# Two-layer adaptive-norm transformer: masking and the order of work in layer 0 attention

**Trace summary.** How to read it: one execution, slowest core, us unless ns; L and a number is a source line. 1 busy time by engine, 2 the same in 40 slices (tenths; PEclk the granted TensorE clock), 3 DMA queues, 4 the chain that set the end, 5 groups by cost and what they waited for, 6 DMA issues and landing times.

```text
span 2942.8 us, 70987 instructions
## 1 busy us (share of the span) xinstructions
PE 2462.4 (84%) x22569; PEld 1825.4 (62%) x22569; DVE 2223.3 (76%) x5869; ACT 1631.6 (55%) x4985; POOL 1508.1 (51%) x1916
## 2 busy tenths in 40 slices
PE   3688888898888988989889888898888888888887
PEld 2467665676655756667566666567665676656766
DVE  7787777877677786877868768787776877778776
ACT  3674447735476364763648535574456735477353
POOL 2583337723486244862458424684346833377233
PEclk6899999999999998999999999999989999999998
DMA  6100100001000100001000010000100001000010
GB/s 239 56 5 9 48 5 13 5 20 37 17 2 5 30 27 17 1 9 30 23 17 5 5 35 18 17 5 5 46 7 16 5 9 48 5 13 5 20 37 9
DMA packets 60842, 68.08 MB, mean 23 GB/s; under 512 B 6505, under 2 KB 53226, under 8 KB 60043
## 3 DMA queue, kind: packets, MB, share of 16 engines
q1 hardware_dynamic: 60430, 63.07, 6.9%
HBM read 46.20 MB, written 16.85 MB: 21 GB/s over the span
## 4 chain that ended last, share of the span: by engine, by line
PE 32%; issue 22%; DVE 22%; POOL 13%; ACT 6%; DVEq 1%; POOLq 1%; ACTq 0%
PE banks L721 7%; PE banks L723 7%; PE banks L722 7%; POOL arena L1237 5%; POOL farena L1291 4%; PE banks L776 2%; PE banks L955 2%; DVE small L1441 2%; POOL arena L1253 2%; ACT arena L1118 2%; DVE xs L1325 1%; DVE arena L1335 1%; DVE arena L1360 1%; DVE mcols L1448 1%; ACT arena L1101 1%
## 5 line engine op out<-in xcount | busy, mean ns | idle before, releaser
L1291 POOL TENSOR_TENSOR farena<-farena 128x256 f16<-128x256 f32 x352 | 237.0, 676 | 554.7 <-ACT farena L1184 554.7
L1282 POOL TENSOR_TENSOR arena<-arena 128x1024 f16<-128x1024 f32 x128 | 272.6, 2129 | 340.6 <-ACT arena L1134 340.6
L1237 POOL TENSOR_SCALAR arena<-arena,small 128x128 f32<-128x128 f32 (+1 forms) x512 | 393.7, 781 | 101.1 <-DVE small L1375 101.1
L721 PE MATMUL banks<-hth,whi 128*128 128x256 f16 x1536 | 429.2, 279 | 3.3 <-DVE farena L1415 3.3
L722 PE MATMUL banks<-htl,whi 128*128 128x256 f16 x1536 | 429.7, 280 | 0.0
L723 PE MATMUL banks<-hth,wlo 128*128 128x256 f16 x1536 | 429.4, 280 | 0.0
L1175 ACT ACTIVATE farena<-banks 128x256 f32<-128x256 f32 x352 | 134.2, 381 | 426.6 <-PE banks L723 360.6
L1127 ACT ACTIVATE arena<-banks 128x1536 f32<-128x1536 f32 x128 | 185.6, 1450 | 213.8 <-PE banks L963 213.7
L1253 POOL TENSOR_TENSOR arena<-arena 128x384 f32<-128x384 f32 x258 | 258.8, 1003 | 49.6 <-DVE arena L1348 49.4
L1118 ACT ACTIVATE arena<-arena,small 128x128 f32<-128x128 f32 (+1 forms) x512 | 277.2, 555 | 0.0
L1413 DVE SCALAR_TENSOR_TENSOR farena<-farena,banks 128x256 f32<-128x256 f32 x352 | 146.7, 417 | 150.7 <-ACT farena L1175 147.6
(11 more groups left out here) (223 smaller groups left out, 8095.6 us busy)
## 6 DMA issues: line engine op xcount, KB each, us to landing
arena<-in_wall_dram SPq DMA_DIRECT2D x16, 730.0 KB, 6.3
gate<-gates_dram SPq DMA_DIRECT2D x32, 256.0 KB, 3.3
stacks<-vl SPq DMA_DIRECT2D x48, 128.0 KB, 2.4
qst<-stacks SPq DMA_DIRECT2D x128, 48.0 KB
kst<-stacks SPq DMA_DIRECT2D x128, 48.0 KB
xin<-in_x_dram SPq DMA_DIRECT2D x18, 256.0 KB, 2.6
stacks<-q1h SPq DMA_DIRECT2D x32, 128.0 KB, 2.4
out_dram<-xs SPq DMA_DIRECT2D x16, 256.0 KB, 2.2
```

Source lines behind the costliest of these rows:

```text
L721: nc.tensor.matmul(dst, lhs[0], rhs[0], start=start, stop=False, skip_group_check=skip)
L1237: nc.gpsimd.tensor_scalar(a, a, ri0[:, y, 2 * t + k:2 * t + k + 1], None, ALU.mult).then_inc(p_norm.handle, 1)
L1282: nc.gpsimd.tensor_tensor(p1l[:, y, 0:1024], p1[:, y, 0:1024], p1h[:, y, 0:1024], ALU.subtract).then_inc(lo_pool.handle, 1)
L1291: nc.gpsimd.tensor_tensor(fl[:, z, :], fa[:, z, :], fh[:, z, :], ALU.subtract)\
```

**Timings so far.**

| | before |
|---|---|
| time, median of 3 runs | 2937.44 us (2934.74 to 2943.38) |
| time of the profiled execution | 2944.64 us |
| its span | 2942.8 us |
| PE busy | 2462.4 us (84%) |
| DVE busy | 2223.3 us (76%) |
| ACT busy | 1631.6 us (55%) |
| POOL busy | 1508.1 us (51%) |
| mean granted TensorE clock | 0.949 |
| chain that ended last, by engine | PE 32%, issue 22%, DVE 22%, POOL 13%, ACT 6% |

**Task.**

```python
q = apply_rope(rms_norm(einsum('btd,ndh->btnh', x, q_kernel), q_norm_scale))
k = apply_rope(rms_norm(einsum('bsd,kdh->bskh', x, k_kernel), k_norm_scale))
mask = (j <= i) & (i - j < 128)
logits = einsum('btkgh,bskh->bkgts', q * scale, k)
logits = where(mask, logits, finfo.min)
probs = softmax(logits)
enc = einsum('bkgts,bskh->btkgh', probs, v)
out = einsum('btnh,nhd->btd', enc, out_kernel)
```

**Modification.**

- The mask, rounded to bfloat16, is kept in `near`. TensorE multiplies it by the identity into the bank of the scores (one matmul for a block, the mask broadcast over both heads), and the products of queries and keys accumulate on top.
- VectorE takes the maxima of both heads with one reduction per block, and no longer writes masked scores to SBUF.
- ScalarE's exponentials read the scores in PSUM. So the scores of a unit wait for the exponentials of the unit before, block by block (`s_exp`), where they waited for the maxima (`s_max`).
- The product with the values (`encode`) of a unit and the split of its result move from step u-3 to step u-4. On TensorE the transposes of the probabilities move: block 0 from the head of the step to behind the first projection, block 1 from ahead of the second projection to the end of the step.
- On ScalarE the middle stages (`MID_AT0`) come ahead of the exponentials of block 1, where they came behind them.
- The float32 mask lies in the space of the low weights during the prologue, and one more small DMA loads it.

```diff
@@ -179,6 +179,7 @@
         idh = sb("idh", [P, P], F16)
         idb = sb("idb", [P, P], BF16)
         tri = sb("tri", [P, 2, P], BF16)
+        near = sb("near", [P, T], BF16)
         ctt = sb("ctt", [P, 2, T], F16)
         small = sb("small", [P, 260], F32)
         NARENA = 24 * 256
...
@@ -287,6 +286,8 @@
         gtmp = wlo[0:B, 18688:18688 + 2 * 4 * D].bitcast(F32)
         edge = wlo[0:1, 25000:25000 + 16 * T].rearrange("p (r n) -> p r n", r=16)
         ramp = wlo[0:1, 29100:29100 + 6 * T].bitcast(F32).rearrange("p (r n) -> p r n", r=3)
+        mask0 = wlo[:, 15200:15968].bitcast(F32)
+        causal = mask0[:, 0:P]
         bhi = wlo[32:34, 20736:20736 + NB]
         blo = wlo[32:34, 20736 + NB:20736 + 2 * NB]
 
...
@@ -448,10 +450,11 @@
                 link(nc.vector.tensor_scalar(ramp[:, 2, :], ramp[:, 0, :], -1.0, None, ALU.mult))
                 nc.vector.tensor_tensor(edge[:, 6, :], ramp[:, 2, :], edge[:, 5, :], ALU.subtract)\
                     .then_inc(edge_ready, 1)
-                dve.wait_ge(ld_con, 48)
+                dve.wait_ge(ld_con, 64)
                 nc.vector.tensor_copy(idh[:, :], ident)
                 nc.vector.tensor_copy(idb[:, :], ident)
                 nc.vector.tensor_copy(tri[:, 0, :], causal)
+                nc.vector.tensor_copy(near[:, :], mask0[:, P:3 * P])
                 dve.wait_ge(tri_mm, 1)
                 nc.vector.tensor_copy(tri[:, 1, :], bank[3][:, 0:P])
 
...
@@ -530,7 +533,7 @@
         qk_rstd = signal("qk_rstd", 2 * U0)
         k_norm = signal("k_norm", 2 * U0)
         s_mm = signal("s_mm", 2 * U0)
-        s_max = signal("s_max", 4 * U0)
+        s_max = signal("s_max", 2 * U0)
         s_shift = signal("s_shift", U0)
         s_exp = signal("s_exp", 4 * U0)
         p_recip = signal("p_recip", 2 * U0)
...
@@ -780,16 +783,19 @@
                 def scores(e):
 
                     wait(misc_free, MISC[("t1", e, 1)])
-                    wait(s_max, 4 * e)
                     y = e % 2
-                    for k in range(2):
-                        last = mm3(bank[3][:, k * P:(k + 1) * P], (qkh[:, y, k, 0:P], qkl[:, y, k, 0:P]),
-                                   (qkh[:, y, 2, 0:P], qkl[:, y, 2, 0:P]), True, True)
-                    last.then_inc(s_mm.handle, 1)
-                    for k in range(2):
-                        last = mm3(bank[4][:, k * T:(k + 1) * T], (qkh[:, y, k, P:T], qkl[:, y, k, P:T]),
-                                   (qkh[:, y, 2, :], qkl[:, y, 2, :]), True, True)
-                    last.then_inc(s_mm.handle, 1)
+                    for t in range(TT):
+
+                        wait(s_exp, 4 * e - 2 + 2 * t)
+                        n = (t + 1) * P
+                        mask = near[:, T - n:T].unsqueeze(1)
+                        nc.tensor.matmul(bank[3 + t][:, 0:2 * n].rearrange("p (k n) -> p k n", k=2), idb[:, :],
+                                         mask.to_broadcast([P, 2, n]), start=True, stop=False, skip_group_check=True)
+                        q = slice(t * P, (t + 1) * P)
+                        for k in range(2):
+                            last = mm3(bank[3 + t][:, k * n:(k + 1) * n], (qkh[:, y, k, q], qkl[:, y, k, q]),
+                                       (qkh[:, y, 2, 0:n], qkl[:, y, 2, 0:n]), False, True, skip=True)
+                        last.then_inc(s_mm.handle, 1)
 
                 def project(e):
 
...
@@ -821,18 +827,18 @@
                     last.then_inc(enc_mm.handle, 1)
 
                 def at0(u):
-                    if 0 <= u - 3 < U0:
-                        p_turn(u - 3, 0)
                     if 0 <= u - 2 < U0:
                         scores(u - 2)
                     if 0 <= u - 1 < U0:
                         qk_turn(u - 1, 0)
+                    if 0 <= u - 4 < U0:
+                        encode(u - 4)
                     if 0 < u < U0:
                         qkv(u, 0)
+                    if 0 <= u - 3 < U0:
+                        p_turn(u - 3, 0)
                     if 0 <= u - 1 < U0:
                         qk_turn(u - 1, 1)
-                    if 0 <= u - 3 < U0:
-                        p_turn(u - 3, 1)
                     if 0 < u < U0:
                         qkv(u, 1)
                     if 0 <= u - 4 < U0:
...
@@ -840,7 +846,7 @@
                     for item in MID_AT0.get(u, []):
                         stage(item)
                     if 0 <= u - 3 < U0:
-                        encode(u - 3)
+                        p_turn(u - 3, 1)
 
                 def ff(f, v):
                     J, wg, wu, wd = ff_dims(f)
...
@@ -874,7 +880,7 @@
                             if j == 0:
                                 wait(misc_free, MISC[("ct", s)])
                             if v < 2:
-                                wait(s_max, 4 * U0)
+                                wait(s_exp, 4 * U0)
                             else:
                                 wait(ce_read, v - 1)
                             nc.tensor.matmul(bank[3 + v % 2][:, 0:T], rows_[:, j * P:(j + 1) * P], ctt[:, s, :],
...
@@ -1114,10 +1120,15 @@
                     if t == 0:
                         wait(s_shift, e + 1)
                     for k in range(2):
-                        a = smx[:, y, k, t * P:t * P + (t + 1) * P]
-                        nc.scalar.activation(a, a, ACT.Exp, bias=nb0[:, y, 2 * t + k:2 * t + k + 1],
+                        n = (t + 1) * P
+                        nc.scalar.activation(smx[:, y, k, t * P:t * P + n], bank[3 + t][:, k * n:(k + 1) * n], ACT.Exp, bias=nb0[:, y, 2 * t + k:2 * t + k + 1],
                                              scale=rs0[:, e % 4, 3 * t + k:3 * t + k + 1],
                                              accum_out=sm0[:, y, 2 * t + k:2 * t + k + 1]).then_inc(s_exp.handle, 1)
+
+                def enc_high(e):
+                    wait(enc_mm, e + 1)
+                    nc.scalar.activation(ench[:, :, :, :].rearrange("p t k n -> p (t k n)"), bank[6][:, :],
+                                         ACT.Copy).then_inc(enc_hi.handle, 1)
 
                 def exps1(w):
 
...
@@ -1139,30 +1150,28 @@
                         u = item[1]
                         if 0 <= u - 1 < U0:
                             key_norm(u - 1, 0)
-                        if 0 <= u - 3 < U0:
-                            p_hi(u - 3, 0)
                         if 0 <= u - 1 < U0:
                             qk_hi(u - 1, 0)
                         if 0 <= u - 1 < U0:
                             key_norm(u - 1, 1)
+                        if 0 <= u - 4 < U0:
+                            enc_high(u - 4)
                         if 0 < u < U0:
                             stats(u, 0)
                         if 0 <= u - 3 < U0:
-                            p_hi(u - 3, 1)
+                            p_hi(u - 3, 0)
                         if 0 <= u - 1 < U0:
                             qk_hi(u - 1, 1)
                         if 0 <= u - 2 < U0:
                             exps(u - 2, 0)
                         if 0 < u < U0:
                             stats(u, 1)
+                        for mid in MID_AT0.get(u, []):
+                            stage(mid)
                         if 0 <= u - 2 < U0:
                             exps(u - 2, 1)
-                        for mid in MID_AT0.get(u, []):
-                            stage(mid)
                         if 0 <= u - 3 < U0:
-                            wait(enc_mm, u - 2)
-                            nc.scalar.activation(ench[:, :, :, :].rearrange("p t k n -> p (t k n)"), bank[6][:, :],
-                                                 ACT.Copy).then_inc(enc_hi.handle, 1)
+                            p_hi(u - 3, 1)
                     elif kind == "first":
                         for t in range(TT):
                             stats(U0, t)
...
@@ -1356,12 +1365,10 @@
                         wait(s_mm, 2 * e + t + 1)
                         dve.sem_inc(passed_dve, 1)
                         n = (t + 1) * P
-                        for k in range(2):
-                            nc.vector.tensor_tensor_reduce(
-                                out=smx[:, y, k, t * P:t * P + n], in0=bank[3 + t][:, k * n:(k + 1) * n],
-                                in1=mask0[:, t * P:t * P + n], scale=1.0, scalar=-3e38, op0=ALU.add,
-                                op1=ALU.max, accum_out=mx0[:, y, 2 * t + k:2 * t + k + 1]).then_inc(s_max.handle, 1)
-                    wait(s_max, 4 * (e + 1))
+                        nc.vector.tensor_reduce(mx0[:, y, 2 * t:2 * t + 2],
+                                                bank[3 + t][:, 0:2 * n].rearrange("p (k n) -> p k n", k=2),
+                                                AX.X, ALU.max).then_inc(s_max.handle, 1)
+                    wait(s_max, 2 * (e + 1))
                     wait(qk_rstd, 2 * (e + 1))
                     nc.vector.scalar_tensor_tensor(
                         out=nb0[:, y, :].rearrange("p (t k) -> p t k", t=TT),
```

(24 more changed lines are left out.)

**Forecast.** The prediction took a loop of ScalarE (4.85 us) and TensorE (3.75 us) to set the steady step: 8.6 us less about 0.25, so 8.35 against 8.32. With about 15 us for middle stages it forecast 2950 us, range 2895 to 2990.

**Effect.** The edit cost 0.8% of the run time.

The changed kernel took 2960.72 us (median of 4 runs, 2957.59 to 2965.43) against 2939.68 us for the kernel before on the same chips: a ratio of 1.008, 95% interval 1.0066 to 1.0095. It is slower by 21 us. Its profiled execution has a span of 2957.4 us, 14.6 us more than that of before, at a mean granted clock of 0.952 (0.949 before).

A forecast was written before the change was run, and what follows sets the result against it.

The forecast's parts named there:

- slower more likely than faster: Whole kernel: chance 0.46 of slower, 0.36 of faster, 0.18 of within 0.3%.
- The steady step hardly moves: Steady attention step: claimed 8.35 us after the change, against 8.32 us before.
- a new ring: Block 1's scores wait for its previous exponentials: ScalarE 4.85 us plus TensorE 3.75 us, less about 0.25 us.
- The old ring: Loop said to set the 8.32 us step: block 1's transposes wait for GpSimd's normalisation; the change takes them out.
- The middle stages cost about 15 us: Three steps per pass where ScalarE serves the middle stage before exponentials: 0.5 to 0.7 us each, over 8 passes.
- The drained end of the attention in a pass may lose a little: The drained end of a stage: may lose a little more, no size given.
- The other side: Strongest way to faster: PSUM exponentials 0.1 us shorter each, loop 8.0 us, some 100 steps gain 0.3 us each: 2907 us.

**Why the prediction came out, and what in it was wrong.**

The time was forecast at 2950 us, in 2895 to 2990 us, slower more likely than faster; the measured time is 2960.72 us against 2939.68 us. The main cause of the slowdown is that ScalarE serves the layer norms of steps 5 and 13 ahead of the exponentials of block 1: with that one exchange undone, the changed kernel took 2921.85 us, 39 us less and 0.7% faster than before. The direction and the place of the loss were forecast; that the time came out within 11 us was luck in part, as two errors of some 30 us nearly cancel. In what follows, a steady step is one of steps 6 to 11 of a pass of layer 0 attention, which repeat alike, and a ring is a chain of waits that leads from one step to the same place in the next.

- **The steady step hardly moves: right, and for the reason given.** The forecast was 8.35 us against 8.32, from a new ring in which the scores wait for ScalarE's exponentials: 4.85 us of ScalarE, 3.75 us of TensorE, less 0.25. Measured: 8.37 us, 4.61 us of ScalarE (from the first statistics at 511.81 us to the end of the last exponential at 516.42 us) and 3.76 us of TensorE and its latency (to the next statistics at 520.18 us). The old ring is gone: the transposes of block 1 no longer wait for GpSimd. What was gained there was given back because the product with the values now stands between the scores and the first projection. With that product moved behind the first projection, and the middle stages put back, the steady step fell to 7.91 us and the time to 2902.81 us.
- **The ring was tied to the wait of scores for exponentials: only half right.** With the new order of work but the old masking, so without that wait, the step was 8.49 us, held by ScalarE's key norm, which stands behind the exponentials and a copy; the wait is one of two ways into the same ring.
- **The middle stages cost about 15 us: the right place, a third of the size.** This is the term that was mis-sized. It was put at 0.5 to 0.7 us in each of 24 steps, an estimate with no row of the trace behind it; those steps lost 48 us, 2.0 us each on average. Undoing the exchange on ScalarE gives 39 us of it back, all in the steps with a layer norm. Two things were missed. The wait itself made such a step 1.35 us longer, since the exponentials stand behind a chain of three engines (TensorE's transposes, VectorE's products, ScalarE's copy); 1.1 us of it goes when the exchange is undone. And TensorE, idle meanwhile, came out of it at half its clock, 1.2 GHz, in 13 of the 16 such steps, which cost 1.65 us more each time. In the router's step the 0.65 us had the forecast size, but not its cause: it stayed when ScalarE's order was put back, and went when the product with the values was moved behind the first projection.
- **What the other steps win was left out.** Steps 1 to 4 and 12 are shorter by 3.9 us in a pass, the steady ones together longer by 0.2 us: 30 us in eight passes that the sum did not have. The new order alone shortens steps 1 to 4 and 12 by 3.2 us in a pass, the masking alone by 0.1 us. The two errors, 33 us too little cost and 30 us too little gain, nearly cancel, and so the time came out close.
- **The drained end of the attention in a pass may lose a little: no loss shows.** From step 15 of the attention to the first statistics of the next pass the mean is 227.0 us, against 227.6 before.
- **The other side, exponentials 0.1 us shorter each from PSUM: smaller.** From the first exponential of a pair (two heads of one block) to the next instruction it took 0.96 us before and 0.87 us after for the pair of block 0, and 1.17 and 1.08 us for that of block 1: 0.045 us each. The Trainium skill, Perfetto Trace Analysis, section "Optimizing Scalar/DVE Operations", puts ScalarE's access overhead at about 93 ns for SBUF and 51 ns for PSUM; the measured difference agrees with theirs.

The masking alone, in the order of before, gave a ratio of 0.9986 (0.9971 to 1.0001) to the time before; the new order alone, with the masking of before, 1.0123 (1.0097 to 1.0149): the order carries the loss.

**What to carry to other kernels.**

In an in-order engine's stream, an instruction that waits for a fresh chain of other engines should not stand ahead of one whose inputs are ready and on which the busiest engine waits: here that cost 39 us. Look for it at every place where a stage is slipped into another. But early is not good by itself: with those exponentials moved further ahead, in front of statistics on which VectorE waits, the kernel lost 54 us. When a change breaks one loop, add up the loop that closes next, engine by engine from one start to the same start, before counting on the gain: here 4.6 us of ScalarE and 3.8 us of TensorE gave the old step again. And price an idle stretch of TensorE with the clock that may follow it: here a step with a layer norm lost 1.35 us without a fall of the clock and 3.00 us with one.

**What the hardware showed that was not expected.**

Behind a wait inside a step that is otherwise full, the granted clock of TensorE fell from 1.00 to 0.50: the engine was busy 1.04 us of 3.00 us, the next 2.00 us show a mean clock of 0.66 and the 2.00 us after them 0.50. It was not in every such step: 13 of 16 had it, though TensorE's wait was 1.96 to 1.97 us in all of them, and the two lengths (12.08 and 10.43 us) repeat to 0.01 us. What decides between the two is not shown.

VectorE's joint maximum over both heads saved little: before, the four masked maxima of a unit took 1.2 us of it (510.22 to 511.41 us in the traced step), after, the two reductions from PSUM took 1.01 us (L1368, at 510.51 us).
